# Causal attention: the mask added in VectorE's pass for the maximum, and a new order of scores, transposes and products

**Profiler page.** The page is one execution under the profiler, slowest core; times in us unless marked ns, Lnnn a source line. Parts: engine busy times, 40 slices in busy tenths (PEclk is TensorE's granted clock), DMA queues, the critical chain, the costliest instruction groups (busy, mean ns, idle before and its releaser), DMA issues.

```text
span 2235.0 us, 40734 instructions
## 1 busy us (share of the span) xinstructions
PE 2087.1 (93%) x15946; PEld 928.8 (42%) x15946; DVE 1586.1 (71%) x1993; ACT 1364.8 (61%) x2717; POOL 206.6 (9%) x385
## 2 busy tenths in 40 slices
PE   7999999999999899999889999999998989999998
PEld 3222222222224322222356656656665434444453
DVE  7999999999954999998545555555555265555553
ACT  4899999999985499999644444444445322222243
POOL 3011101010112301111000000000000010000000
PEclk7999999999999699999999999999999999999999
DMA  3000101010010201111001010010101135545420
GB/s 94 7 22 15 29 21 30 14 31 21 21 26 0 54 12 29 28 28 32 2 4 24 11 24 14 11 24 14 20 11 20 26 69 123 123 115 129 113 64 19
DMA packets 107005, 82.42 MB, mean 37 GB/s; under 512 B 54848, under 2 KB 89536, under 8 KB 102864
## 3 DMA queue, kind: packets, MB, share of 16 engines
q1 hardware_dynamic: 105728, 78.99, 15.4%
q10 hardware_dynamic: 528, 0.66, 0.1%
q0 software_dynamic: 576, 0.36, 0.1%
HBM read 62.98 MB, written 2.42 MB: 29 GB/s over the span
## 4 chain that ended last, share of the span: by engine, by line
PE 38%; DVE 6%; ACT 4%; issue 1%; DMA 1%; POOL 0%; POOLq 0%; SPq 0%; DVEq 0%
PE ps L1755 7%; PE ps L2067 5%; PE ps L2083 5%; PE ps L2079 5%; PE ps L1768 4%; PE ps L1729 3%; DVE canm L1892 3%; PE ps L1782 3%; ACT cap_long L1843 2%; PE ps L1734 2%; DVE capT_long L1882 1%; PE ps L1749 1%; PE ps L1327 1%; PE ps L1400 1%; ACT cap_short L1843 1%
## 5 line engine op out<-in xcount | busy, mean ns | idle before, releaser
L1067 DVE TENSOR_REDUCE a0nm<-ps 128x2 f32<-128x1024 f32 x512 | 587.2, 1217 | 11.4 <-PE ps L934 9.3
L1045 ACT ACTIVATE a0p<-ps 128x512 f32<-128x512 f32 x1024 | 544.2, 599 | 60.9 <-PE ps L954 44.5
L968 PE MATMUL ps<-a0p,a0vst 128*32 128x256 f32 x4096 | 328.8, 393 | 27.3 <-ACT a0p L1045 13.8
L1067 DVE TENSOR_REDUCE a1nm<-ps 128x2 f32<-128x1024 f32 x256 | 294.9, 1218 | 8.8 <-PE ps L934 7.9
L1045 ACT ACTIVATE a1p<-ps 128x512 f32<-128x512 f32 x512 | 275.6, 596 | 34.7 <-PE ps L954 25.8
L954 PE MATMUL ps<-a0qm,a0k 32*128 32x512 bf16 x1024 | 277.1, 387 | 0.0
L1892 DVE TENSOR_REDUCE canm<-ps 128x1 f32<-128x128 f32 (+7 forms) x256 | 182.1, 753 | 115.2 <-PE ps L1755 114.6
L1843 ACT ACTIVATE cap_long<-ps,canm 128x1024 f32<-128x1024 f32 (+3 forms) x128 | 121.6, 953 | 190.1 <-DVE canm L1892 190.1
L2124 ACT ACTIVATE ex_s<-ps 128x512 f32<-128x512 f32 x128 | 76.4, 597 | 252.9 <-PE ps L2079 252.9
L934 PE MATMUL ps<-a0k,a0q 32*128 32x512 bf16 x1024 | 203.8, 396 | 18.1 <-DVE a0nm L1067 15.8
L2213 DVE TENSOR_TENSOR ex_su<-ex_s,ps 128x512 f32<-128x512 f32 x128 | 88.1, 688 | 116.0 <-PE ps L2083 115.6
(11 more groups left out here) (320 smaller groups left out, 2521.9 us busy)
## 6 DMA issues: line engine op xcount, KB each, us to landing
ex_wb<-ex_w_dram SPq DMA_DIRECT2D x62, 512.0 KB, 6.1
carrow<-car_dram SPq DMA_DIRECT2D x32, 256.0 KB, 4.4
xc_res<-a0rec SPq DMA_DIRECT2D x15, 256.0 KB
a0q<-a0parts_sb SPq DMA_DIRECT2D x95, 32.0 KB, 2.0
a1q<-a1parts_sb SPq DMA_DIRECT2D x94, 32.0 KB
a0k<-a0parts_sb SPq DMA_DIRECT2D x90, 32.0 KB, 2.0
a1k<-a1parts_sb SPq DMA_DIRECT2D x84, 32.0 KB
f2wg<-in_ex_gate SPq DMA_DIRECT2D x32, 64.0 KB, 1.8
```

The lines of the kernel that those rows point to most:

```text
L968: last = pe.matmul(R.ps[32 * j:32 * j + 32, 6, cols], vst[:, g, s, j * HG // 4, :], p[:, s % 2, j, cols], start=(g == 0 and s == 0 and hal ...
L1045: act.activation(p[:, s % 2, e, :], R.ps[:, score_bank(n), :], ACT.Exp).then_inc(exp_done, 1)
L1067: dve.tensor_reduce(nm[:, u % 2, tb, 2 - 2 * z:4 - 2 * z, hf], R.ps[:, bank:bank + 2, :], X_AXIS, ALU.max, negate=True).then_inc(bank_free, 1)
```

**Starting point.**

| | us |
|---|---|
| median of 3 runs | 2236.03 (2235.01 to 2236.98) |
| the profiled execution: time, span | 2236.78, 2235.0 |
| TensorE matmul busy, whole span | 2087.1 (93%) |
| VectorE busy | 1586.1 (71%) |
| ScalarE busy | 1364.8 (61%) |
| causal stage: first and last start of its score matmuls | 1134.2, 1738.7 |

**Reference program.**

```python
latent_kv = x @ w_kv_down
kv = latent_kv @ w_kv_up
k, v = (kv[..., :HD], kv[..., HD:])          # HD = 16 * 64
q = x @ w_q
att = jnp.einsum('bqhd,bkhd->bhqk', q, k) * HEAD_SIZE ** (-0.5)
att = jnp.where(causal, att, -jnp.inf)
att = jax.nn.softmax(att, axis=-1)
y = jnp.einsum('bhqk,bkhd->bqhd', att, v)
return y @ w_out
```

**Modification.** The mask is no longer a matmul: one VectorE instruction reads the scores from PSUM and the mask from SBUF, writes the negated masked row into the tile of the exponentials and gives the minimum of it, which is the negated maximum. ScalarE takes the exponential in place, from SBUF, with scale -1. The mask is a row of 1024 columns in the space of the norm's centred x: zeros written by GpSimd and the 128 masked columns loaded at the start of the second half, both waited for by VectorE; the 128x128 bf16 tile and its load in the first half are gone. Scores wait for the maxima of the tile before and no longer for its exponentials. The order in a pair was: short transposes, long scores, the previous long product, projections (in half of the pairs), first head's long transposes, next short scores, second head's long transposes, short product, projections (in the other half). It is now: long scores, short transposes, the previous long product, projections (all pairs), next short scores, first head's long transposes, short product, second head's long transposes. All engines follow it.

```diff
@@ -29,6 +29,7 @@
 HEADS = 16
 LAYERS = 4
 NEG = -1e30
+LARGEST = float(np.finfo(np.float32).max)
 LN_EPS = 1e-5
 LAMBDA_INIT = float(0.8 - 0.6 * np.exp(-0.3 * 12))
 HID = 512
@@ -1607,7 +1608,7 @@
     pre = "ca"
     sb = lambda n, s, d=F32: ctx.enter_context(nc.sbuf_tensor(pre + n, s, d))
     sem = lambda n: nc.alloc_semaphore(pre + n)
-    w, late = W.qkv, W.late
+    w, late = W.qkv, R.xc[:].rearrange("p c t -> p (c t)")[:, 0:T]
     q, k = sb("q", [128, 2, B, T]), sb("k", [128, 2, B, T])
     v = sb("v", [128, 2, B, 8, C])
     p = [sb("p_short", [128, 2, CW]), sb("p_long", [128, 2, T])]
@@ -1650,9 +1651,9 @@
         return n % PER_BATCH == PER_BATCH - 1
 
 
-    def pieces(n, at_end):
+    def pieces(n):
         hp, j = n // PER_STEP, n % PER_STEP
-        if hp + 1 == STEPS or (n % PER_BATCH >= 2) != at_end:
+        if hp + 1 == STEPS:
             return []
         first = 3 * (j // 2) + 2 * (j % 2)
         return [(hp + 1, m) for m in range(first, first + (1 if j % 2 else 2))]
@@ -1661,10 +1662,9 @@
     groups = [(("project", 0, m), "da"[m % 2]) for m in range(PIECES)]
     for n in range(PAIRS):
         groups += [(x, "da"[i]) for i, x in enumerate(short_turns(n))]
-        groups += [(("project", *x), "d") for x in pieces(n, False)]
+        groups += [(("project", *x), "da"[i]) for i, x in enumerate(pieces(n))]
         groups += [(x, "ad"[i]) for i, x in enumerate(long_turns(n, 0))]
         groups += [(x, "da"[i]) for i, x in enumerate(long_turns(n, 1))]
-        groups += [(("project", *x), "da"[i]) for i, x in enumerate(pieces(n, True))]
     number = {what: g for g, (what, _m) in enumerate(groups)}
     moved_by_a, moved_by_d = [0], [0]
     for _what, mover in groups:
@@ -1700,6 +1700,7 @@
                 sp.dma_start(rrow[PH * hh:PH * hh + PH, :].rearrange("p (t q) -> p t q", q=128),
                              r_dram[b:b + 1, hh::2, :].broadcast_to([PH, 8, 128])).then_inc(r_in, 16)
 
+        sp.dma_start(late[:, T - 128:T], dram["late"]).then_inc(W.late_loaded, 16)
         load_weights(2)
         for hp in range(STEPS):
             for b in range(B):
@@ -1741,20 +1742,15 @@
             if not long and n % PER_STEP == 0:
                 settled(number["project", hp, 7])
             if scores_of(n, long):
-                pe.wait_ge(exp_done, scores_of(n, long))
+                pe.wait_ge(max_done, scores_of(n, long))
             full = (tb + 1) * 128
             end = tb // 4
-            width = full - end * CW
-            for hh in range(2):
-                pe.matmul(R.ps[:, 2 * hh + end, width - 128:width], R.identb[:], late[:], start=True, stop=False,
-                          skip_group_check=True)
             for c in range(end + 1):
                 cols = min(CW, full - c * CW)
                 for hh in range(2):
                     rows = slice(PH * hh, PH * hh + PH)
                     last = pe.matmul(R.ps[:, 2 * hh + c, 0:cols], q[rows, hp % 2, b, tb * 128:(tb + 1) * 128],
-                                     k[rows, hp % 2, b, c * CW:c * CW + cols], start=c != end, stop=True,
-                                     skip_group_check=True)
+                                     k[rows, hp % 2, b, c * CW:c * CW + cols], start=True, stop=True)
                     if c == end:
                         last.then_inc(s_full, 1)
 
@@ -1775,8 +1771,8 @@
             settled(last_turn(n, long))
             if not long and n % PER_STEP == 0:
                 settled(number["project", hp, PIECES - 1])
-            if not long and j == 0 and n:
-                pe.wait_ge(pv_out, 2 * (n // PER_BATCH))
+            if j == 0 and n >= PER_BATCH:
+                pe.wait_ge(pv_out, 2 * (n // PER_BATCH) - 1 + long)
             for s in range(tb + 1):
                 for hh in range(2):
                     last = pe.matmul(R.ps[PH * hh:PH * hh + PH, 6 + tb // 4, (tb % 4) * 128:(tb % 4 + 1) * 128],
@@ -1784,27 +1780,24 @@
                                      start=(s == 0), stop=(s == tb))
             last.then_inc(pv_done, 1)
 
-        pe.wait_ge(W.late_loaded, 16)
         for m in range(PIECES):
             project(0, m)
         score(0, 0)
         for n in range(PAIRS):
+            score(n, 1)
             for x in short_turns(n):
                 turn(x)
-            score(n, 1)
             if n:
                 product(n - 1, 1)
-            for x in pieces(n, False):
+            for x in pieces(n):
                 project(*x)
+            if n + 1 < PAIRS:
+                score(n + 1, 0)
             for x in long_turns(n, 0):
                 turn(x)
-            if n + 1 < PAIRS:
-                score(n + 1, 0)
+            product(n, 0)
             for x in long_turns(n, 1):
                 turn(x)
-            product(n, 0)
-            for x in pieces(n, True):
-                project(*x)
         product(PAIRS - 1, 1)
 
     def projected(hp, m):
@@ -1839,9 +1832,8 @@
             for hh in range(2):
                 a = scores_of(n, long) + hh
                 act.wait_ge(max_done, a + 1)
-                src = R.ps[:, 2 * hh:2 * hh + 2, :].rearrange("p a c -> p (a c)")[:, 0:(tb + 1) * 128]
-                act.activation(p[long][:, hh, 0:(tb + 1) * 128], src, ACT.Exp, bias=nm[:, a % 4:a % 4 + 1],
-                               accum_out=rs[:, b, tb, hh:hh + 1]).then_inc(exp_done, 1)
+                row = p[long][:, hh, 0:(tb + 1) * 128]
+                act.activation(row, row, ACT.Exp, bias=nm[:, a % 4:a % 4 + 1], scale=-1.0, accum_out=rs[:, b, tb, hh:hh + 1]).then_inc(exp_done, 1)
 
         def take(n):
             hp, b, _j = place(n)
@@ -1858,14 +1850,14 @@
             exponential(n, 1)
             if n and ends_batch(n - 1):
                 take(n - 1)
+            for x in pieces(n):
+                move(("project", *x))
             for x in long_turns(n, 0):
                 move(x)
             if n + 1 < PAIRS:
                 exponential(n + 1, 0)
             for x in long_turns(n, 1):
                 move(x)
-            for x in pieces(n, True):
-                move(("project", *x))
         take(PAIRS - 1)
 
     def on_dve(dve):
@@ -1881,6 +1873,7 @@
             else:
                 dve.tensor_copy(*turned(*what[1:], R.ps[:, bank, :])).then_inc(t_d, 1)
 
+
         def maximum(n, long):
             tb = row_tile(n, long)
             for hh in range(2):
@@ -1889,7 +1882,8 @@
                 if a >= 4:
                     dve.wait_ge(exp_done, a - 3)
                 src = R.ps[:, 2 * hh:2 * hh + 2, :].rearrange("p a c -> p (a c)")[:, 0:(tb + 1) * 128]
-                dve.tensor_reduce(nm[:, a % 4:a % 4 + 1], src, X_AXIS, ALU.max, negate=True).then_inc(max_done, 1)
+                dve.tensor_tensor_reduce(p[long][:, hh, 0:(tb + 1) * 128], src, late[:, T - (tb + 1) * 128:T], -1.0, LARGEST,
+                                         ALU.add, ALU.min, nm[:, a % 4:a % 4 + 1]).then_inc(max_done, 1)
 
         def invert(n):
             b = place(n)[1]
@@ -1898,27 +1892,27 @@
                 dve.wait_ge(r_out, 16 * (n // PER_BATCH - 1))
             dve.reciprocal(rinv[:, b], rs[:, b]).then_inc(inv_done, 1)
 
+        dve.wait_ge(W.late_loaded, 17)
         for m in range(PIECES):
             move(("project", 0, m))
         maximum(0, 0)
         for n in range(PAIRS):
+            maximum(n, 1)
             for x in short_turns(n):
                 move(x)
-            maximum(n, 1)
-            for x in pieces(n, False):
+            for x in pieces(n):
                 move(("project", *x))
+            if n + 1 < PAIRS:
+                maximum(n + 1, 0)
             for x in long_turns(n, 0):
                 move(x)
-            if n + 1 < PAIRS:
-                maximum(n + 1, 0)
             if ends_batch(n):
                 invert(n)
             for x in long_turns(n, 1):
                 move(x)
-            for x in pieces(n, True):
-                move(("project", *x))
 
     def on_pool(pool):
+        pool.memset(late[:, 0:T - 128], 0.0).then_inc(W.late_loaded, 1)
         for n in range(PER_BATCH - 1, PAIRS, PER_BATCH):
             hp, b, _j = place(n)
             pool.wait_ge(r_in, 32 * (n // PER_BATCH + 1))
...
-    W2.late, W2.late_loaded = tile(held, "late", [128, 128], BF16), nc.alloc_semaphore("late_loaded")
+    W2.late_loaded = nc.alloc_semaphore("late_loaded")
...
-        def load_late(pool):
-            pool.dma_start(W2.late[:], dram["late"]).then_inc(W2.late_loaded, 16)
-
-        norm = after_mix.norm = Norm(R, 2, 0, W2, after_mix.ready, pool_program=load_late)
+        norm = after_mix.norm = Norm(R, 2, 0, W2, after_mix.ready)
```

**Estimate beforehand.** The prediction took TensorE to bound the causal attention and summed -26 (mask) -16 (gaps) +6 (stall) +1 (mask load) = -35 us, giving 2201 us, 8 times in 10 between 2184 and 2222.

**Effect.** The edit saved 2.8% of the run time.

The changed kernel takes 2173.64 us (median of 4 runs, 2171.8 to 2175.37) against 2235.52 us (4 runs, 2234.27 to 2236.98) for the one before: 61.9 us less, a ratio of 0.9724 with a 95% interval of 0.9712 to 0.9735. The profiled execution took 2171.8 us, its span is 2170.0 us.

A forecast was written before the change was run, and what follows sets the result against it.

The forecast's parts named there:

- The bound: Causal attention: TensorE bounds it, matmuls busy 556.6 of 600 us; only TensorE work removed or TensorE gaps closed bring time.
- The mask's term: Mask matmuls ahead of each score block removed: 0.20 us for each of 128 blocks, about 26 us less.
- The gaps' term: TensorE's gaps in causal attention: two thirds of 18.4 us waiting for the long exponential closed, 12 us; 16 us in all.
- the early release: Score banks shared by short and long scores: scores wait only for the maxima, no longer for exponentials; no price of its own.
- the filling of the copies' latency: Causal stage: products fill the latency of copies, a little more gained beyond the 12 us of closed gaps.
- The stall behind the maxima: Second projection waits for VectorE's short-transpose copy behind both long maxima: some 0.5 us in part of 64 pairs, about 6 us back.
- The fused pass: VectorE writes the row while finding the maximum: same cost per row expected as the reduction, 1220 ns at 128x1024, 688 at 512.
- The way to the other side: Fused pass taking twice the reduction: VectorE gains about 180 us of work, time about 2290 us; slower overall had chance 0.11.
- The mask's load at the stage's start: Loading the mask at the start of the stage: under 2 us once, counted as 1 us in the sum.

**Why the prediction was right in direction and wrong in size.**

The main cause of the 62 us is that TensorE, which bounds the causal stage, hardly stands idle there any more: its time without a matmul between the first and the last scores fell from 44.7 to 7.4 us, and its work by 25.2 us. Two edits make the idle time go. The new order put back alone, with the old mask and the old wait of the scores, took 2204.2 us, 32 us less than the kernel before beside it (2236.0 us), and its idle time is 15.2 us. Letting the scores start when the maxima are done, and no longer the exponentials, is worth up to another 19 us in that order: with this wait alone put back the changed kernel took 2192.9 us instead of 2173.6, and its idle time is 18.5 us. Between the first and last scores the difference is 16.5 us, of which up to 3.4 us is TensorE's clock, at half speed twice. Taking the mask matmuls away is worth 11 us in the new order, where the old wait is kept, and 12.8 us in the old order, where nothing stands in their place. 32 + 11 + 19 is the result.

**The bound was right.** The prediction said that only TensorE work removed or TensorE gaps closed bring time. In the changed kernel TensorE is busy for 534.6 of the stretch's 542.0 us, VectorE for 326.0 and ScalarE for 306.5.

**The mask's term was twice too large.** It took 26 us, from 0.20 us between the start of the mask pair and the first scores, times 128 blocks. With the matmuls simply left out, the kernel took 2223.1 us, 12.8 us less. The distance from start to start was right and the step from it to a saving was not: the mask hid part of the entry into the scores. The step from the first of four transposes to the scores fell only from 0.67 to 0.56 us. TensorE's busy time did fall by 25.2 us, near the 26, but that is not the mask's matmuls alone: from the kernel with the order alone to the one with the new mask and the old wait it fell by 16.9 us, and its idle time rose by 3.3 us. The step from the last transpose into what follows (medians) is 0.109 us into the mask and, with the mask left out, 0.203 us into the scores; the first load of the mask starts 0.107 us ahead of its matmul, that of the scores 0.002 us. The weight loads in the kernel before (mean ns of one):

```profile
L1782 PEld LDWEIGHTS ps<-capT_long,cav 128*64 128x64 f32 x1642 | 88.3, 137 | 27.3 <-issue 25.4
L1768 PEld LDWEIGHTS ps<-ident_res,cap_long 128*128 128x128 f32 x822 | 88.0, 140 | 84.5 <-issue 38.5 <-ACT capT_long L1834 18.3 <-DVE caq L1880 13.4
L1755 PEld LDWEIGHTS ps<-cak,caq 64*128 64x128 f32 x756 | 62.3, 185 | 42.8 <-issue 29.7
...
L1749 PEld LDWEIGHTS ps<-late,identb_res 128*128 128x128 bf16 x252 | 21.9, 97 | 8.0 <-ACT cap_long L1843 5.2 <-issue 1.7
```

The length of the load is not what makes the entry 0.09 us longer: transposes into products, whose loads take 137 ns and not 185, also step 0.20 us. What does differ is that the mask's load ran while the transposes still did; why the f32 loads of scores and products did not, no run shows. The Trainium skill, page "TensorE: Matmul & The Clock Gate", section "LDWEIGHTS (loading the stationary operand)", has a load's time in ns as its columns over 1.2, whatever the contraction dimension; that makes an estimate of 107 ns for 128 columns. The bf16 load of 97 ns is near it, and the two f32 loads with 128 columns, 140 ns for the transposes and 185 ns for the scores, are not; here the measured rows decide.

**The gaps' term is the step that failed.** The prediction counted the largest of TensorE's waits, 18.4 us of long transposes for the long exponential, took two thirds of it, 12 us, added a little for copies that products would hide, and came to 16 us; 6 us of that it gave back for a new stall. The order alone gave 32 us and with the early release 51 us, the new stall already paid. Two things were left out of the sum or priced too low.

The first are the transpose banks. There are two, shared with the projections, and a group of transposes needs the copy of the group before last. In the kernel before TensorE waited 18.7 us for such copies and another 5.0 us for the short exponential, beside the 18.4 us. The new order puts TensorE work (long scores, a product, projections, short scores) between nearly all groups, each copy hides behind it: with the order alone 1.5 us of such waits is left, in the changed kernel 2.5 us. Two changes of the order show what one such place is worth: with the long scores behind the short transposes the kernel took 2217.6 us, 44 us more than the changed kernel, and in 520 us of the stage TensorE waited 28.0 us for VectorE's copies; with the short product behind both heads' transposes it took 2204.0 us, 30 us more, and TensorE waited 21.0 us for ScalarE's copies in as long a part. These two prices do not add up to the order's 32 us, as each makes a joint of two groups that the kernel before did not have either. The projections, now in every pair and copied by both engines, were not tried by themselves. The prediction named the filling of the copies' latency, but priced it at a few us.

The second is the early release, which it named with no price. In the old order it is worth little: the new mask, early release and all, took 2226.1 us there, and the mask simply left out 2223.1 us, and the release shortened the way into the next short scores by 1.2 us in sum. The release alone was not run in the old order. In the new order the next short scores follow the long ones within 6 us and would wait for both exponentials: the matmuls of the scores take 158.2 us of the stretch, from start to start, with the old wait and 143.1 us without.

**The stall behind the maxima came, as small as said.** The prediction gave 6 us back for projections that wait for VectorE's copy of the short transposes, which now stands behind both long maxima. The distances between projection matmuls grew from 61.5 to 68.4 us, 7 us; the weight loads of the projections waited for that copy 28 times. With the long scores and their maxima put behind the short transposes and their copy, they are 61.5 us again. Projections pay nothing for it in sum (79.2 and 79.7 us), because the step from a product into them fell as much: those behind the short product had waited for copies of long transposes, 5.0 us in sum.

**The fused pass costs what was expected.** 1222 ns for 128x1024 against 1220 ns for the reduction, 689 ns for 128x512 where 688 was expected; the read of the scalar, 83 ns, overlaps it, and the passes of the two heads start 1.15 us apart instead of 1.14. The way to the other side, a pass of twice the length, did not happen.

**The mask's load at the stage's start costs nothing.** From the first projection to the first score it is 13.04 us before and 12.99 us after; 1 us was counted.

**What to carry to other kernels.**

When an engine has two banks to write and others copy them out, count every joint where two groups for these banks meet, from start to start: that sum is the gap to close, and the largest row of a list of waits is only part of it. A short matmul that sits between a wait and a long one can be worth less than its distance to the next, as the next one's entry then shows; leaving it out gives the price before anything is moved elsewhere. When an order brings two users of the same buffer closer together, ask what frees the buffer: the same earlier release closed about 1 us in the old order and was worth 13 to 19 us in the new one.

**What the runs showed of the hardware.**

A VectorE instruction that adds two f32 operands, one from PSUM and one from SBUF, writes the row and keeps its minimum takes no longer than a reduction that only reads: 1222 and 1220 ns for 128x1024. The read of the scalar, 83 ns, overlaps the end of the pass and ends 8 ns behind it; two such passes in a row start 1.15 us apart, two reductions 1.14 us.

ScalarE's exponential of 128x1024 in place from SBUF takes 1147 ns, and 1115 ns from PSUM (640 columns: 819 and 791 ns), a difference of some 30 ns. With the old order the new mask's transposes take 5.2 us more of the stretch than with the mask left out; how much of that is these 30 ns no run shows.

In the two kernels with the new order and the old wait, TensorE's granted clock was at the lower of its two levels (1.2 of 2.4 GHz) twice within the stretch, for 3.4 us each. In the changed kernel with the old wait both times came right behind its two longest waits, of 2.13 and 2.12 us ahead of short scores; in the changed kernel, where no wait of TensorE's matmuls in the stretch is longer than 1.6 us, the clock stayed at the upper level. The first of them in windows of 1 us (TensorE's busy time first, then the loads', VectorE's and ScalarE's; the granted clock, as a share of full speed, is the third number from the end):

```profile
1632.00:1633.00 1.00, 0.03 (x2) 0.00 (x0) 1.00 (x3) 1.00 (x3) 0.00 (x0) 1.00 0.00 0
1633.00:1634.00 1.00, 0.00 (x0) 0.00 (x0) 0.17 (x1) 1.00 (x2) 0.00 (x0) 1.00 0.06 16
1634.00:1635.00 1.00, 0.84 (x6) 0.51 (x7) 0.11 (x1) 1.00 (x4) 0.00 (x0) 1.00 0.00 0
1635.00:1636.00 1.00, 1.00 (x8) 0.77 (x6) 0.67 (x4) 0.59 (x3) 0.00 (x0) 0.72 0.00 0
1636.00:1637.00 1.00, 1.00 (x6) 0.57 (x6) 0.69 (x1) 1.00 (x5) 0.00 (x0) 0.50 0.00 0
```

TensorE had stood since about 1632.0, ran again at 1634.16, and the clock fell from about 1635.4, when it was already at work: the wait was paid for a second time, with 1.7 us at most.
